# Two token groups more in pairs, the turned scale at full width, and the preparation of the weight sums moved

### What is the reference?

```python
scale = cond @ norm_w.T + 1.0
ms = jnp.mean(x * x, axis=-1, keepdims=True)
h = x * (scale[:, None, :] * jax.lax.rsqrt(ms + EPS))
u = h @ up_w.T
val, gate = jnp.split(u, 2, axis=-1)
h = val * jax.nn.gelu(gate, approximate=False)
hq = h + jax.lax.stop_gradient(act_quant(h) - h)       # round to 8 bits with one scale per token
wq = down_w + jax.lax.stop_gradient(weight_quant(down_w) - down_w)   # -1, 0 or 1, times the mean
y = hq @ wq.T
return y + x
```

### What does the change do?

It makes three edits in one:

- The first pair begins at group 10 and no longer at 12, so there are 26 pairs and 52 phases. The squares, the rms of tiles 3 and 4, the rescaled weights and the second half of the weight sums are prepared one or two groups earlier, and bank numbers go through `at(u)`.
- `weight_sum_low(0, ...)` is done in groups 4 and 5, between rounding (`quantise_step`, `sum_downed`) and `combine`, and no longer after `combine` in groups 5 and 6.
- In the opening the turned scale is made 128 columns wide per half of D (one column for each token, where it was one for each of 8 batch rows). Three warming matmuls stand ahead of it where there were five. The multiplication that gives the natural scale comes behind the first half of group 0, and the maximum of the first gate weights is taken before it.

```diff
-    W0, W1 = 12, 62
+    W0, W1 = 10, 62
...
-        behind = 5 if g < 10 else 4 if g < W1 else 3 if g < G else 0
+        behind = 5 if g < 9 else 4 if g < W1 else 3 if g < G else 0
...
+    def at(u):
+        return u % US if u < NJ * W0 else (u - NJ * W0) % US
...
-        scaleT = sb("scaleT", [P, KD, BT], fp32)
+        scaleT = sb("scaleT", [P, KD, P], fp32)
...
             def next_rms(g):
-                if g % NG == 1 and g // NG + 1 < NT:
-                    rms_of(g // NG + 1)
+                if g in (5, 7):
+                    rms_of((g - 1) // 2)
...
-            rms_of(W0 // NG + 1)
...
-                if g % NG < 2:
-                    squares(g // NG + 1, 2 * (g % NG))
-                elif g + 2 >= W0:
-                    squares(W0 // NG + 1, 2 * (g + 2 - W0))
+                if g >= 4:
+                    squares(g // 2, 2 * (g % 2))
+                if g + 2 >= W0:
                     sums_high(g + 2 - W0)
...
-                nc.vector.tensor_scalar(scaleT[:, :, :].rearrange("p k b -> p (k b)"), ps_scaleT[:, 0:KD * BT], 1.0, None,
+                nc.vector.tensor_scalar(scaleT[:, :, :].rearrange("p k t -> p (k t)"), ps_scaleT[:, 0:D], 1.0, None,
...
-                nc.vector.tensor_tensor(hT32[:, g, :, :].rearrange("p k (b s) -> p (k b) s", s=SP_B),
-                                        ps_xT[g][:, 0:D].rearrange("p (c s) -> p c s", s=SP_B),
-                                        scaleT[:, :, :].rearrange("p k b -> p (k b)").unsqueeze(2)
-                                        .broadcast_to([P, KD * BT, SP_B]), ALU.mult).then_inc(hT32_ready, 1)
+                nc.vector.tensor_tensor(hT32[:, g, :, :].rearrange("p k t -> p (k t)"), ps_xT[g][:, 0:D],
+                                        scaleT[:, :, :].rearrange("p k t -> p (k t)"), ALU.mult).then_inc(hT32_ready, 1)
...
+            weight_max(0, GATE)
             scale_max()
-            weight_max(0, GATE)
...
                 sum_downed(g)
+                if g in (4, 5):
+                    weight_sum_low(0, (GATE, VAL)[g - 4])
                 combine(g, 0)
                 if g == 5:
                     ternary_down_weights()
-                    weight_sum_low(0, GATE)
                 if g == 6:
-                    weight_sum_low(0, VAL)
-                if g == 7:
                     joint_weights()
-                if g in (9, 10):
-                    weight_sum_low(1, (GATE, VAL)[g - 9])
+                if g in (7, 8):
+                    weight_sum_low(1, (GATE, VAL)[g - 7])
...
-                    ins = nc.tensor.matmul(ps_scaleT[:, k * BT:(k + 1) * BT], norm_sb[:, k * P:(k + 1) * P],
-                                           cond_sb[:, 0:BT], start=True, stop=True)
+                    ins = nc.tensor.matmul(ps_scaleT[:, k * P:(k + 1) * P], norm_sb[:, k * P:(k + 1) * P],
+                                           cond_rep[:, :, :].rearrange("c b s -> c (b s)"), start=True, stop=True)
...
             turn_x(0)
-            keep_awake(5)
+            keep_awake(3)
             pe.wait_ge(cn_padded, 1)
             pe.wait_ge(cond_loaded, 16)
+            pe.wait_ge(rep_ready, 1)
             first_scale()
             turn_x(1)
-            pe.wait_ge(rep_ready, 1)
             nc.tensor.matmul(ps_rep[:, 0:D], cond_rep[:, :, :].rearrange("c b s -> c (b s)"), norm_sb,
                              start=True, stop=True).then_inc(rep_summed, 1)
+            half(0, 0, GATE)
             nc.tensor.matmul(ps_nat[:, 0:D], cond_sb, norm_sb, start=True, stop=True).then_inc(nat_summed, 1)
-            half(0, 0, GATE)
             half(1, 0, GATE)
```

More of the change, by code:

```diff
@@ L178, in cond_bitlinear_ffn @@
         u_last = unit(G - 1, NJ - 1)
-        last_bank = {G - 3: ps_val[unit(G - 1, 0) % US], G - 2: ps_gate[unit(G - 1, 1) % US]}
+        last_bank = {G - 3: ps_val[at(unit(G - 1, 0))], G - 2: ps_gate[at(unit(G - 1, 1))]}
         def y_bank(g):
@@ L370, in loads @@
                 t, n = g // NG, g % NG
-                if n == (0 if paired(g) else 2) and t + 2 < NT:
+                if (g == W0 or n == (0 if paired(g) else 2)) and t + 2 < NT:
                     load_scale(t + 2)
@@ L596, in gelu @@
                 if NJ * W0 <= u < NJ * W0 + US:
-                    if u % US == 2:
+                    if at(u) == 2:
                         act.wait_ge(h_b_ready, NPH - 1)
                     else:
-                        act.wait_ge(h_a_ready, NPH - 1 + u % US)
+                        act.wait_ge(h_a_ready, NPH - 1 + at(u))
                 elif u >= US:
@@ L604, in gelu @@
                 act.wait_ge(gate_ready, u + 1)
-                nc.scalar.activation(gel[:, u % US, :], ps_gate[u % US][:, :], ACT.Gelu, scale=scale)\
+                nc.scalar.activation(gel[:, at(u), :], ps_gate[at(u)][:, :], ACT.Gelu, scale=scale)\
                     .then_inc(gelu_ready, 1)
@@ L671, in last_take @@
                 nc.scalar.copy(qT_last[:, 0:NF // NJ, :].rearrange("p f t -> p (f t)").bitcast(int16),
-                               ps_gate[(u_last + 1) % US][:, :].bitcast(int16)[:, 0:CW]).then_inc(last_qT[0], 1)
+                               ps_gate[at(u_last + 1)][:, :].bitcast(int16)[:, 0:CW]).then_inc(last_qT[0], 1)
             for n in range(F32G):
@@ L694, in squares @@
             def squares(t, n):
-                if 2 <= t < NT:
+                if NG * t + n < W0 + 8:
                     square(t, n)
@@ L755, in _ @@
                 if p == 0:
-                    one_square(g // NG + 2, 0)
+                    one_square(g // NG + 2, g % NG)
                 one_square((g + 1) // NG + 2, (g + 1) % NG)
@@ L906, in combine @@
                 dve.wait_ge(val_ready, u + 1)
-                nc.vector.scalar_tensor_tensor(act_h[:, g % HA, j, :], ps_val[u % US][:, :], scale, gel[:, u % US, :],
+                nc.vector.scalar_tensor_tensor(act_h[:, g % HA, j, :], ps_val[at(u)][:, :], scale, gel[:, at(u), :],
                                                ALU.mult, ALU.mult).then_inc(h_ready, 1)
@@ L994, in last_part @@
                 dve.wait_ge(last_half, i + 1)
-                nc.vector.scalar_tensor_tensor(act_h[:, (G - 1) % HA, NJ - 1, lo:hi], ps_val[(u + i) % US][:, 0:hi - lo],
-                                               comp[:, NJ - 1, VAL:VAL + 1], gel[:, u % US, lo:hi], ALU.mult, ALU.mult)\
+                nc.vector.scalar_tensor_tensor(act_h[:, (G - 1) % HA, NJ - 1, lo:hi], ps_val[at(u + i)][:, 0:hi - lo],
+                                               comp[:, NJ - 1, VAL:VAL + 1], gel[:, at(u), lo:hi], ALU.mult, ALU.mult)\
                     .then_inc(last_h, 1)
@@ L1018, in last_group @@
                 nc.vector.tensor_copy(qT_last[:, NF // NJ:NF, :].rearrange("p f t -> p (f t)").bitcast(int16),
-                                      ps_gate[(u_last + 2) % US][:, :].bitcast(int16)[:, 0:CW]).then_inc(last_qT[1], 1)
+                                      ps_gate[at(u_last + 2)][:, :].bitcast(int16)[:, 0:CW]).then_inc(last_qT[1], 1)
                 sum_y(g - 3)
@@ L1253, in half @@
                 if NJ * W0 <= u < NJ * W0 + US:
-                    n = u % US
+                    n = at(u)
                     if s == GATE:
@@ L1272, in half @@
                 if s == GATE:
-                    into(ps_gate[u % US], g, j, s).then_inc(gate_ready, 1)
+                    into(ps_gate[at(u)], g, j, s).then_inc(gate_ready, 1)
                 else:
-                    into(ps_val[u % US], g, j, s).then_inc(val_ready, 1)
+                    into(ps_val[at(u)], g, j, s).then_inc(val_ready, 1)
             def last_val():
@@ L1284, in last_val @@
                     pe.wait_ge(h_ready, before(u + i))
-                    bank = ps_val[(u + i) % US]
+                    bank = ps_val[at(u + i)]
                     parts = [(left[:, p, k, :], w, k) for p, w in ((0, w_hi), (0, w_lo), (1, w_hi)) for k in range(KD)]
@@ L1296, in last_turn @@
                     pe.wait_ge(q_half, j + 1)
-                    bank = ps_gate[(u_last + 1 + j) % US][:, :].bitcast(fp16)
+                    bank = ps_gate[at(u_last + 1 + j)][:, :].bitcast(fp16)
                     for f in range(NF // NJ):
```

### What does the profiler show before the change?

The page is one execution under the profiler, slowest core; times in us unless marked ns, Lnnn a source line. Parts: engine busy times, 40 slices in busy tenths (PEclk is TensorE's granted clock), DMA queues, the critical chain, the costliest instruction groups (busy, mean ns, idle before and its releaser), DMA issues.

```text
span 371.5 us, 6540 instructions
## 1 busy us (share of the span) xinstructions
PE 366.8 (99%) x1931; PEld 193.2 (52%) x1931; DVE 311.1 (84%) x618; ACT 274.5 (74%) x492; POOL 200.8 (54%) x280
## 2 busy tenths in 40 slices
PE   8999999999999999999999999999999999999996
PEld 6444454555555554555455555545555554555555
DVE  3799799978898888889888888988888888888786
ACT  2656877658878888887888788788878878776641
POOL 2228711554666657566765756676575667643110
PEclk9999999999999999999999999999999999999999
DMA  7363456497774948587575768758577755537554
GB/s 221 143 208 77 114 117 131 110 179 146 193 149 103 174 89 198 120 205 129 119 151 107 195 119 205 122 133 149 106 194 116 164 120 122 109 76 165 76 116 141
DMA packets 128843, 52.10 MB, mean 140 GB/s; under 512 B 120296, under 2 KB 124200, under 8 KB 128808
## 3 DMA queue, kind: packets, MB, share of 16 engines
q1 hardware_dynamic: 128520, 51.43, 63.6%
q10 hardware_dynamic: 288, 0.26, 0.2%
HBM read 13.60 MB, written 8.52 MB: 60 GB/s over the span
## 4 chain that ended last, share of the span: by engine, by line
PE 97%; DVE 2%; issue 0%; DVEq 0%
PE ps_y L1324 14%; PE ps_gate L1191 13%; PE ps_gate L1192 13%; PE ps_gate L1193 13%; PE ps_val L1191 7%; PE ps_val L1192 7%; PE ps_val L1193 7%; PE ps_gate L1179 3%; PE ps_gate L1182 3%; PE ps_gate L1184 3%; PE ps_val L1182 3%; PE ps_val L1184 3%; PE ps_val L1179 3%; PE ps_val L1172 1%; PE ps_gate L1172 1%; PE ps_gate L1141 1%
## 5 line engine op out<-in xcount | busy, mean ns | idle before, releaser
L940 DVE TENSOR_REDUCE tmax<-act_h 128x1 f32<-128x1024 f32 x63 | 76.4, 1213 | 0.9
L489 POOL TENSOR_TENSOR act_h<-val_b,gel 128x512 f32<-128x512 f32 x50 | 63.5, 1270 | 14.5 <-issue 9.5
L660 ACT ACTIVATE q_grid<-act_h,trec 128x1024 f16<-128x1024 f32 x60 | 68.3, 1139 | 3.3 <-DVE trec L949 3.3
L1324 PE MATMUL ps_y<-dw_q,qT 128*128 128x256 bf16 x488 | 62.8, 273 | 0.0
L480 POOL TENSOR_TENSOR sums_hl<-sums,sums_hl 128x512 f16<-128x512 f32 x25 | 28.9, 1158 | 61.5 <-ACT sums_hl L618 61.5
L1324 PEld LDWEIGHTS ps_y<-dw_q,qT 128*128 128x128 f16 x488 | 47.7, 98 | 17.7
L922 DVE TENSOR_TENSOR val_b<-ps_gate,cross 128x512 f32<-128x512 f32 x50 | 34.6, 692 | 26.3 <-PE ps_gate L1193 26.3
L652 ACT ACTIVATE gel<-ps_gate,comp 128x512 f32<-128x512 f32 x50 | 34.4, 687 | 5.9
L914 DVE TENSOR_TENSOR ps_val<-ps_gate,cross 128x512 f32<-128x512 f32 x50 | 35.0, 700 | 3.7 <-PE ps_gate L1193 0.8
L1191 PE MATMUL ps_gate<-wt_hi,sumsT 128*128 128x512 f16 x100 | 37.9, 379 | 0.0
L1192 PE MATMUL ps_gate<-wt_lo,sumsT 128*128 128x512 f16 x100 | 37.9, 379 | 0.0
(11 more groups left out here) (179 smaller groups left out, 833.6 us busy)
## 6 DMA issues: line engine op xcount, KB each, us to landing
x_sb<-x SPq DMA_DIRECT2D x15, 512.0 KB, 4.7
out<-y_out SPq DMA_DIRECT2D x15, 512.0 KB, 3.5
scale_tok<-scale_dram SPq DMA_DIRECT2D x15, 128.0 KB
w_in<-up_wT SPq DMA_DIRECT2D x3, 512.0 KB, 8.4
dw<-down_wT SPq DMA_DIRECT2D x1, 1024.0 KB, 5.8
qT<-q_grid SPq DMA_TRANSPOSE x63, 3.2
w_in<-up_wT SPq DMA_DIRECT2D x2, 256.0 KB, 4.2
out<-y_out SPq DMA_DIRECT2D x4, 128.0 KB, 2.3
```

The costliest lines, as they stand in the source:

```text
L489: nc.gpsimd.tensor_tensor(act_h[:, g % HA, j, :], val_b[:, p % 2, :], gel[:, 2 + p % 2, :], ALU.mult)\
L660: nc.scalar.activation(q_grid[:, g % 2, :], act_h[:, g % HA, :, :].rearrange("p j c -> p (j c)"), ACT.Copy, scale=trec[:, g % 2:g % 2 + 1] ...
L940: nc.vector.tensor_reduce(tmax[:, i:i + 1], act_h[:, g % HA, :, :], AX.XY, ALU.max, apply_absolute_value=True).then_inc(tmax_ready, 1)
L1324: ins = nc.tensor.matmul(y_bank(g)[:, 0:D], qT[:, g % QS, f, :], dw_q[:, f, :], start=(f == 0), stop=(f == NF - 1))
```

### How fast was the old version?

| | |
|---|---|
| time, median of 3 runs | 372.84 us (372.2 to 373.4) |
| profiled execution: its own time, its span | 373.33 us, 371.5 us |
| busy share of the span: PE, DVE, ACT, POOL | 99%, 84%, 74%, 54% |
| share of PE in the chain that ended last | 97% |
| granted TensorE clock | 1.00 over the whole span |
| PE busy in 22-60, 60-82, 82-110 us | 38.00 of 38, 22.00 of 22, 27.98 of 28 |
| DVE busy in 22-60, 60-82, 82-110 us | 33.78, 19.21, 23.81 us |
| one write of 16 columns to `scaleT`, one of 256 columns to `scale_nat` (DVE, from PSUM) | 0.17 us, 0.42 us |
| one `weight_sum_low` (DVE, 1024 columns), one multiply of a group into `own` (two take 0.87) | 1.27 us, 0.44 us |

### What happened to the run time?

The edit cost 0.69% of the run time.

The changed kernel takes 375.34 us (median of 4 runs, 375.18 to 375.53), the kernel before, run beside it, 372.52 us (372.13 to 373.40). The ratio is 1.0069 with a 95% interval of 1.0051 to 1.0088. The profiled execution took 375.44 us, with a span of 373.6 us, 2.1 us longer than before.

A forecast was written before the change was run, and what follows sets the result against it. The prediction took TensorE to bound the kernel where the change acts, 97% of the chain. Two paired groups (1.30 us) plus the opening (0.3 us) gave 1.6 us saved, so 371.2 us, range 370.5 to 372.5 us.

The forecast's parts named there:

- TensorE bounds this stretch, and two paired groups save 1.30 us: Groups 10 and 11: TensorE busy 38.00 of 38 us; pairing cuts each from 6.05 to 5.40 us, saving 2 x 0.65 us.
- VectorE would reach the first phase about half a microsecond later, and a down product would hide it: Start of the pairs: VectorE about half a microsecond later against TensorE than before, hidden by the down product there.
- The strongest way to the other side: At the joint: VectorE and ScalarE free banks late, TensorE waits some 2 us, 373.3 us; slower by over 0.3% given 0.06.
- The low parts of the first half of the weight sums cost little in VectorE's early waits for a gelu: Groups 4 and 5: the low parts fall where VectorE waited 1.2 and 1.5 us for a gelu, adding no work.
- The opening gains 0.3 us: Opening: two warming matmuls fewer save 0.43 us, less the turned scale's growth; net gain about 0.3 us.
- The growth of the turned scale: Opening, TensorE: widening from 8 to 128 columns a matmul adds 0 to 0.2 us to four pieces taking 0.65 us.
- The wider write on VectorE: Opening, ahead of the first projection: the turned scale's write grows from 0.17 to 0.42 us, about covered by TensorE work.

### Why was the prediction wrong?

It forecast 371.2 us (370.5 to 372.5) and faster; the kernel took 375.34 us against 372.52 us.

- **Main cause of the measured outcome.** Starting the pairs two groups earlier brings TensorE to the joint, where the unpaired groups end and the pairs begin, before VectorE, with ScalarE and GpSimd in its chain, is done with the work ahead of it. VectorE's last combine there starts 4.36 us behind TensorE, and about 3.4 us of TensorE time are lost, more than the 1.3 us that the paired groups save. With 2.1 us of VectorE's work left out in groups 7 and 8, and TensorE's work unchanged, the combine was 2.27 us behind and the kernel took 373.25 us, 2.1 us less. With the new opening and VectorE's weight work at its new places, but the pairs starting at group 12, it took 373.22 us beside 372.86 us for the kernel before, and TensorE did not wait at the joint.
- **TensorE bounds this stretch, and two paired groups save 1.30 us: right as far as the work goes.** The page shows 8 matmuls fewer, and a paired group still takes 5.41 us. But a stretch where TensorE is busy for 38.00 of 38 us says who bounds it now, not how near the next engine is. VectorE was busy for 14.06 of 15 us from 52 to 67 us before the change.
- **VectorE would reach the first phase about half a microsecond later, and a down product would hide it: the step that failed.** It came 4.36 us behind TensorE, where at the old joint it was 0.30 us, and nothing hid it. Two things were left out. First, the slack was read at the old joint, where VectorE waited 1.30 us for TensorE. The new joint is behind group 9, and there the trace of before has the combine at 68.95 us against TensorE's down product at 67.00 us, 1.95 us late. Second, 2.4 us came on top, and only a small part of it is work: in the kernel with the same weight work on VectorE but pairs from group 12, this combine was 1.81 us late, with 43.35 us of VectorE's work ahead of it against 43.68 us. The rest is idle time of VectorE, 2.87 us from 49 us on against 0.66 us, most of it in four waits before combines. There ScalarE does the gelu late, behind its own share of the preparation for the pairs; the first gelu of group 9 started at 69.02 us against 66.01 us. The prediction counted VectorE's instructions and put this waiting at nothing. It also placed the low parts and the multiplies of the first pairs in groups 8 and 9; they ran in groups 7 and 8, and between the two combines of group 9 VectorE had nothing to do but wait 0.86 us for a gelu.
- **The strongest way to the other side, VectorE and ScalarE free banks late and the time is 373.3 us: the right kind of cause, too small.** It put the wait at 2 us; TensorE waited 2.84 us and lost 3.4 us. The banks were those of the down products: they waited 1.28 and 1.56 us for additions that VectorE does behind its other work. That these waits are a symptom is shown by the run in which the catch-up of the down products came three groups later: VectorE's last combine was as late as before (4.35 us), TensorE waited 1.75 us for a gelu in their place, and the kernel took 376.11 us.
- **The low parts of the first half of the weight sums cost little in VectorE's early waits for a gelu: right.** With these pieces back behind the combine the kernel took 376.53 us, 1.2 us more, and TensorE waited 3.8 us at the joint in place of 2.8 us. The intervals of the two ratios to before overlap, so the size is not certain.
- **The opening gains 0.3 us: wrong, it gained nothing.** The growth of the turned scale was put at 0 to 0.2 us and measured 0.45 us (0.65 to 1.10 us), which takes back the 0.43 us of two warming matmuls. The wider write on VectorE, put down as covered, was in the chain: 0.43 us for the scale and 0.43 us for turned h stand ahead of the first projection, and that projection took 1.98 us where a later one takes 1.72 us. The first fp16 matmul came 0.05 us later than before. With the opening and the moved weight work but pairs from group 12, the ratio to before was 1.0006 (0.9997 to 1.0016).
- **What stays open.** With the low parts left out the kernel took 373.25 us, still about 1.3 us above what the saved work alone would give beside the 373.27 us of the kernel before (373.27 - 1.3 = 372.0 us). Adding the late catch-up made it worse, 373.97 us. There TensorE waited 0.8 and 0.2 us for the turned sums and own blocks, issued behind turns of rounded groups. That these turns would be next is seen; a kernel with them issued first was not tried, nor was any that gives VectorE's pieces to another engine. The part of ScalarE and GpSimd is read from traces and was not tested: no run takes the cast of the sums from ahead of the gelus of group 9, or puts back by themselves the squares, which now stand ahead of gelus in groups 6 and 7 (four instructions, 0.80 us in the chain at 55.28 us) where VectorE waits 0.66 and 0.21 us.

The Trainium skill (Perfetto Trace Analysis, section "Optimization Strategies") says to work on the engines that block the matmul engine when it idles for them. The traces agree: with 2.1 us of VectorE's work left out, TensorE's waits at the joint fell from 2.8 to 1.1 us.

### What carries over to other kernels?

When a change moves a joint earlier, read the other engines' lateness at the new place of the joint, not their idle time at the old one: the start of their last hand-over against TensorE's next instruction (here 1.95 us late and hidden by buffers), plus the work that moves ahead of it. Then follow the fixed order of each engine in between: moved work on ScalarE and GpSimd came ahead of gelus, and VectorE waited 2.2 us more for them, though its own work was nearly unchanged. A high busy share alone does not tell: in the stretch from 52 to 67 us VectorE was busy for 14.45 of 15 us in the kernel with pairs from group 12, where TensorE never waited, and for 14.38 us in the changed one. And when TensorE waits for one thing there, moving that one wait only uncovers the next, as long as the late engine has the same work to do.

### What did the runs show of the hardware?

The clock can fall around a short pause. With the down products caught up later, TensorE stood still for 1.75 us at the joint, did three matmuls at a granted clock of 1.00, waited 0.34 us more, and was then at 0.50, until about 74.4 us. Chain of that run:

```profile
71.48 0.43 PE ps_val L1191
71.91 0.43 PE ps_val L1192
...
75.53 0.22 PE ps_gate L1190
```

A matmul of 512 columns took 0.43 us in it and 0.22 us behind it. By the Trainium skill (TensorE: Matmul & The Clock Gate, section "Part 1: The HAM clock gate") the clock has two states, 1.2 and 2.4 GHz; the trace agrees, with 0.50 and 1.00. In the changed kernel two pauses of 1.28 and 1.56 us, with 3.8 us of work between them, left the clock at 1.00 throughout. And one kernel can do either: of the seven executions with the late catch-up three had a granted clock of 0.995 over the span, two had 0.999 and two 1.000.

The cost of the wide scale was the other surprise: four fp32 pieces of 8 columns took 0.65 us, four of 128 columns 1.10 us, so the width was not free although the narrow ones took 0.16 us each.
